# Moving the layer-norm scale-and-shift pass from ScalarE to VectorE in a linear-attention and ternary-FFN block on eight cores

## The chip, the cores and the metric

The kernel runs on one Trainium2 chip with all eight cores. Each core takes one of the eight sequences of the batch and runs the same program; the cores share nothing but the memory of the chip. The time of a run is the device time of the slowest core in microseconds (us).

## What is computed

Per sequence `x` of 4096 rows by 2048 columns:

```python
def ref(x):                                     # x: [8, 4096, 2048] f32
    x = x + attn(layernorm(x, eps=1e-5))
    return x + ffn(layernorm(x, eps=1e-5))

def attn(x):
    q, k, v = x @ Wq, x @ Wk, x @ Wv            # weights [2048, 2048]
    kvt = cumsum(k * v, axis=-2) * (sqrt(2048) / 4096)
    return (q * kvt) @ Wo.T

def ffn(x):                                     # inner width 8192
    h = gelu(bitlinear(x, w_fc))
    return bitlinear(h, w_proj)

def bitlinear(x, w):                            # eps 1e-6
    xn = layer_norm(x)
    return quant(xn) @ ternary(w).T             # w to {-1, 0, 1} * mean|w|
```

## The kernel before

The 4096 rows are worked off in eight tiles of 512 rows, one after the other; a tile is four blocks of 128 rows (`NBA = 4`). For each tile the program goes through these phases:

- `tile_load`: SyncE (SP) starts four loads of 1 MB, one block each, into `xb`.
- `phase_A` (L391 to L425): the first layer norm. For each block in turn: four BN_STATS (L398) and one BN_AGGR (L402) on VectorE, a square root on ScalarE (L405), a reciprocal (L409) and `nm1 = -mean * r1` (L411) on VectorE, then the scale-and-shift pass `xn = xb * r1 + nm1` over 128x2048 f32 to bf16 on ScalarE (L415). `transpose_block` (L356 to L370) then turns the block with 16 transposes on TensorE (L359) into two PSUM tiles `pt`, each of which VectorE copies into `xnT` (L366).
- `phase_B`: the K, V and Q products (L438), 768 matmuls of 512 columns, with weights streamed through the three slots of `wat` by SP.
- `phase_C`: the running sum of `k * v` and the product with `q`.
- `phase_D`: transposes of that product, the Wo product (L532) added into `xb` (L543), and then the second layer norm, block by block as in `phase_A`: L551, L556, L559 (square root), L563, L565 (times the weight scale), L568 (`nm2`), the scale-and-shift pass L572 on ScalarE, transposes and copies.
- `phase_E` and `phase_F`, twice (two blocks at a time): the 2048 to 8192 product (L596) with Gelu on ScalarE (L606), a third layer norm applied by VectorE in place on `h` in bf16 (L614 to L636), transposes of `h` (L656), and the 8192 to 2048 product (L682) with weights `wpj` that POOL's queue streams; then the result is added to `xb` (L701) and stored by POOL's queue.

In tile 0, `phase0_matrix` runs once before `phase_D` for `w_fc` and once behind it for `w_proj`: two passes over the weights on ScalarE (L274 for the mean of the absolute values, L312 and L316 for the signs), an addition on VectorE (L320) and stores by POOL's queue. Before it, POOL's queue converts Wk, Wv, Wq and Wo to bf16 in memory by DMA (L243).

The order of the work is the order in which the Python code emits it. `emit` appends each instruction to its engine's list with the waits on the semaphores of the engines or DMA slots that its inputs and outputs need; every engine works its list strictly in that order. So on VectorE the two copies L366 of a block stand ahead of the four BN_STATS of the next block, and a tile's 64 transposes on TensorE stand ahead of its first product L438 (or L596). `xn` has two halves, used by the blocks in turn.

Of the kernel before, what the change touches and what calls it, by code (L numbers as in the profile page):

```python
# [12 lines left out]
AF = mybir.ActivationFunctionType  # L13
ALU = mybir.AluOpType
# [3 lines left out]
D = 2048  # L18
# [112 lines left out]
def build_program(S, T, dbg=False):  # L131
# [41 lines left out]
    with contextlib.ExitStack() as es:  # L173
        E = es.enter_context
        xb = E(nc.sbuf_tensor("xb", [128, NBA * D], F32))
        xn = E(nc.sbuf_tensor("xn", [128, 2 * D], BF16))
# [19 lines left out]
        r1 = E(nc.sbuf_tensor("r1", [128, NBA], F32))  # L196
        r2 = E(nc.sbuf_tensor("r2", [128, NBA], F32))
        r3 = E(nc.sbuf_tensor("r3", [128, NBF], F32))
        nm1 = E(nc.sbuf_tensor("nm1", [128, NBA], F32))
        nm2 = E(nc.sbuf_tensor("nm2", [128, NBA], F32))  # L200
# [27 lines left out]
        emit, dma = bd.emit, bd.dma  # L228
# [110 lines left out]
        def xsl(i, b, e4=None):  # L339
            base = b * D  # L340
            if e4 is None:
                return xb[:, base:base + D]
            return xb[:, base + e4 * 512: base + (e4 + 1) * 512]
# [49 lines left out]
        def phase_A(i, t_xin):  # L393
            t_xnT = {}
            for b in range(NBA):
                pb = b % 2
                for c in range(4):
                    emit("ve", lambda e, _b=b, _c=c, _i=i: e.bn_stats(  # L398
                        stA[:, _b * 24 + _c * 6:_b * 24 + (_c + 1) * 6],
                        xsl(_i, _b, _c)),  # L400
                        rd=[("x", b, c)], wr=[("stA", b, c)], deps=[t_xin[b]])
                t_mv = emit("ve", lambda e, _b=b: e.bn_aggr(  # L402
                    mv1[:, 2 * _b:2 * _b + 2], stA[:, _b * 24:(_b + 1) * 24]),
                    rd=[("stA", b, cc) for cc in range(4)], wr=[("mv1", b)])
                t_sq = emit("act", lambda e, _b=b: e.activation(  # L405
                    r1[:, _b:_b + 1], mv1[:, 2 * _b + 1:2 * _b + 2], AF.Sqrt,
                    bias=np.float32(1e-5)),
                    rd=[("mv1", b)], wr=[("r1", b)], deps=[t_mv])
                t_r = emit("ve", lambda e, _b=b: e.reciprocal(  # L409
                    r1[:, _b:_b + 1], r1[:, _b:_b + 1]), wr=[("r1", b)], deps=[t_sq])  # L410
                t_nm = emit("ve", lambda e, _b=b: e.tensor_scalar(  # L411
                    nm1[:, _b:_b + 1], mv1[:, 2 * _b:2 * _b + 1], r1[:, _b:_b + 1],
                    -1.0, ALU.mult, ALU.mult),
                    rd=[("mv1", b), ("r1", b)], wr=[("nm1", b)], deps=[t_r])
                t_xn = emit("act", lambda e, _b=b, _pb=pb, _i=i: e.activation(  # L415
                    xn[:, _pb * D:(_pb + 1) * D], xsl(_i, _b), AF.Identity,
                    bias=nm1[:, _b:_b + 1], scale=r1[:, _b:_b + 1]),
                    rd=[("r1", b), ("nm1", b)] + [("x", b, ee) for ee in range(NED)],
                    wr=[("xa", pb)], deps=[t_nm, t_xin[b]])
                t_xnT.update({(b, hh): tk for hh, tk in transpose_block(  # L420
                    lambda _d, _pb=pb: xn[:, _pb * D + _d * 128:_pb * D + (_d + 1) * 128],
                    lambda _h, _b=b: xnT[:, _b * D + _h * 1024:_b * D + (_h + 1) * 1024],
                    [("xa", pb)], lambda _h, _b=b: [("xT", _b, _h)],
                    [t_xn]).items()})
            return t_xnT  # L425
# [87 lines left out]
        def phase_D(i, t_vhat):  # L513
            t_vT = {}
            for b in range(NBA):
                t_vT.update({(b, hh): tk for hh, tk in transpose_block(
                    lambda _d, _b=b: qv[:, _b * D + _d * 128:_b * D + (_d + 1) * 128],
                    lambda _h, _b=b: kv[:, _b * D + _h * 1024:_b * D + (_h + 1) * 1024],
                    [("qv", b, ee) for ee in range(NED)],
                    lambda _h, _b=b: [("kv", _b, 2 * _h), ("kv", _b, 2 * _h + 1)],  # L520
                    [t_vhat[(b, ee)] for ee in range(NED)]).items()})

            t_x1 = {}
            for e4 in range(NED):
                sl = next_wat()
                t_w = dma("sp", s_wat[sl], wat[:, sl * ND * 512:(sl + 1) * ND * 512],
                          wo_b4[e4], wr=[("wat", sl)], deps=[cast_toks["o"]])
                for b in range(NBA):
                    bank = next_pa()
                    tm = None  # L530
                    for d in range(ND):
                        tm = emit("pe", lambda e, _sl=sl, _b=b, _d=d, _bk=bank: e.matmul(  # L532
                            pa[_bk][:, :],
                            kv[:, _b * D + _d * 128:_b * D + (_d + 1) * 128],
                            wat_view(_sl)[:, _d, :],
                            start=(_d == 0), stop=(_d == ND - 1)),
                            rd=[("wat", sl), ("kv", b, 0), ("kv", b, 1),
                                ("kv", b, 2), ("kv", b, 3)] if d in (0, ND - 1) else (),
                            war=[("pa", bank)] if d == 0 else (),
                            wr=[("pa", bank)] if d == ND - 1 else (),  # L540
                            deps=[t_w, t_vT[(b, 0)], t_vT[(b, 1)]] if d == 0 else (),
                            inc=(d == ND - 1))
                    t_x1[(b, e4)] = emit("ve", lambda e, _b=b, _e=e4, _bk=bank, _i=i: e.tensor_tensor(  # L543
                        xsl(_i, _b, _e), xsl(_i, _b, _e), pa[_bk][:, :], ALU.add),
                        rd=[("pa", bank)], wr=[("x", b, e4)], deps=[tm])

            t_xqT = {}
            for b in range(NBA):
                pb = b % 2
                for c in range(4):  # L550
                    emit("ve", lambda e, _b=b, _c=c, _i=i: e.bn_stats(  # L551
                        stA[:, _b * 24 + _c * 6:_b * 24 + (_c + 1) * 6],
                        xsl(_i, _b, _c)),
                        rd=[("x", b, c)], wr=[("stA", b, c)],
                        deps=[t_x1[(b, c)]])
                t_mv = emit("ve", lambda e, _b=b: e.bn_aggr(  # L556
                    mv2[:, 2 * _b:2 * _b + 2], stA[:, _b * 24:(_b + 1) * 24]),
                    rd=[("stA", b, cc) for cc in range(4)], wr=[("mv2", b)])
                t_sq = emit("act", lambda e, _b=b: e.activation(  # L559
                    r2[:, _b:_b + 1], mv2[:, 2 * _b + 1:2 * _b + 2], AF.Sqrt,  # L560
                    bias=np.float32(1e-11), scale=np.float32(1.000001)),
                    rd=[("mv2", b)], wr=[("r2", b)], deps=[t_mv])
                t_r = emit("ve", lambda e, _b=b: e.reciprocal(  # L563
                    r2[:, _b:_b + 1], r2[:, _b:_b + 1]), wr=[("r2", b)], deps=[t_sq])
                t_rg = emit("ve", lambda e, _b=b: e.tensor_single_scalar(  # L565
                    r2[:, _b:_b + 1], r2[:, _b:_b + 1], thgf[:, 3:4], ALU.mult),
                    rd=[("fcthg",)], wr=[("r2", b)], deps=[t_r])
                t_nm = emit("ve", lambda e, _b=b: e.tensor_scalar(  # L568
                    nm2[:, _b:_b + 1], mv2[:, 2 * _b:2 * _b + 1], r2[:, _b:_b + 1],
                    -1.0, ALU.mult, ALU.mult),  # L570
                    rd=[("mv2", b), ("r2", b)], wr=[("nm2", b)], deps=[t_rg])
                t_a2 = emit("act", lambda e, _b=b, _pb=pb, _i=i: e.activation(  # L572
                    xn[:, _pb * D:(_pb + 1) * D], xsl(_i, _b), AF.Identity,
                    bias=nm2[:, _b:_b + 1], scale=r2[:, _b:_b + 1]),
                    rd=[("r2", b), ("nm2", b)] + [("x", b, ee) for ee in range(NED)],
                    wr=[("xa", pb)],
                    deps=[t_nm] + [t_x1[(b, ee)] for ee in range(NED)])
                t_xqT.update({(b, hh): tk for hh, tk in transpose_block(
                    lambda _d, _pb=pb: xn[:, _pb * D + _d * 128:_pb * D + (_d + 1) * 128],
                    lambda _h, _b=b: xqT[:, _b * D + _h * 1024:_b * D + (_h + 1) * 1024],  # L580
                    [("xa", pb)], lambda _h, _b=b: [("xT", _b, _h)],
                    [t_a2]).items()})
            return t_x1, t_xqT
# [243 lines left out]
```

How the kernel before makes its waits and increments, by code:

```python
        def op(eng, _waits=tuple(waits), _fn=fn, _inc=inc):  # L84
            for src, v in _waits:
                eng.wait_ge(src.sem, v)
            ins = _fn(eng)
            if _inc:
                ins.then_inc(mysem.sem, 1)
# [22 lines left out]
        def op(eng, _waits=tuple(waits), _dst=dst, _src=src, _kw=kw):  # L112
            for s, v in _waits:
                eng.wait_ge(s.sem, v)
            eng.dma_start(_dst, _src, **_kw).then_inc(slot.sem, 16)
# [10 lines left out]
    def raw_wait(self, stn, tok):  # L126
        src, v = tok
        self.st[stn].ops.append(lambda eng, _s=src, _v=v: eng.wait_ge(_s.sem, _v))
```

## Time and profile before

| what | value |
|---|---|
| median of two runs | 9220.04 us (8931.37 and 9508.7) |
| profiled execution, its own time | 8855.14 us |
| span of its slowest core (core 5) | 8853.6 us |
| spans of the eight cores | 8730.1 to 8853.6 us |
| busy: TensorE matmul, VectorE, ScalarE, GpSimd | 6182.6, 1822.5, 1255.8, 534.4 us |

The profile is one execution on the slowest core. A row of a timeline gives start, duration, engine, line of the kernel, operation, output and inputs, and in brackets how long the engine had been idle and what ended that. PE is TensorE's matmul, PEld its weight load, DVE is VectorE, ACT is ScalarE, POOL is GpSimd, and SPq and POOLq are the DMA queues of SyncE and GpSimd. A row that ends in x4 stands for four instructions in a row.

### The profile page before, as it was taken

The page shows a single profiled execution, that of the slowest core. Times are in us where ns is not written, and L with a number is a line of the kernel's source. Part 1 is how long each engine was busy: PE and PEld are TensorE (multiplying, and loading weights), DVE is VectorE, ACT ScalarE, POOL GpSimd, SP SyncE. Part 2 cuts the span into 40 slices and gives each one's busy share as a digit, 9 for nine tenths or more (in the row PEclk, how much of TensorE's full clock was granted, in tenths as well). Part 3 has the DMA queues.
Part 4 walks back from the last instruction along what each step waited for, and adds up shares of the span by engine and source line. Part 5 has one row for each costly group of instructions (what it writes and reads, how often), then busy time and mean ns, then how long its engine had stood idle before and what let it go on. Part 6 is the DMA issues. An engine that isn't in the chain of part 4 may idle for free.

```text
span 8853.6 us, 84827 instructions; the slowest of 8 cores (8730.1 to 8853.6 us)
## 1 busy us (share of the span) xinstructions
PE 6182.6 (70%) x30984; PEld 2918.2 (33%) x30984; DVE 1822.5 (21%) x2893; ACT 1255.8 (14%) x1217; POOL 534.4 (6%) x948
## 2 busy tenths in 40 slices
PE   2600200078797879788887888788888888889787
PEld 1200100034343434333443444343433344334333
DVE  1102201111222122212222222222221222122212
ACT  0146446610001000100010001000000000000100
POOL 0001000100000000010000000000000000000000
PEclk8855655589898989899999999899999999779889
DMA  8988768766534753465445543554356435553465
GB/s 147 196 264 217 192 214 237 210 230 267 197 127 181 276 209 114 176 258 203 162 171 228 219 171 157 209 233 181 134 209 247 186 118 214 214 200 125 188 238 191
DMA packets 260453, 1750.51 MB, mean 198 GB/s; under 512 B 22353, under 2 KB 104402, under 8 KB 104402
## 3 DMA queue, kind: packets, MB, share of 16 engines
q0 software_dynamic: 199424, 1174.47, 38.0%
q1 hardware_dynamic: 60626, 570.62, 19.0%
q8 instruction: 260, 4.26, 0.2%
q14 instruction: 143, 1.17, 0.0%
HBM read 1174.57 MB, written 100.66 MB: 144 GB/s over the span
## 4 chain that ended last, share of the span: by engine, by line
PE 58%; DMA 24%; issue 7%; DVE 6%; ACT 5%; DVEq 0%; ACTq 0%; POOL 0%; POOLq 0%; SPq 0%
PE pa L596 21%; PE pa L682 15%; PE pa L438 13%; DMA wpj<-wpj_b 10%; PE pa L532 5%; DMA h<-wfct 3%; DMA wfc_b<-h 2%; DMA wpj_b<-h 2%; DMA h<-wpjt 2%; PE pt L359 2%; ACT h L316 1%; ACT h L274 1%; DMA wat<-wfc_b 1%; DMA wv_b<-wvt 1%; DMA wq_b<-wqt 1%
## 5 line engine op out<-in xcount | busy, mean ns | idle before, releaser
L596 PE MATMUL pa<-wat,xnT 128*128 128x512 bf16 x8192 | 1828.9, 388 | 528.3 <-DMA wat<-wfc_b 528.1
L682 PE MATMUL pa<-wpj,hqT 128*128 128x512 bf16 x8192 | 1926.0, 394 | 301.9 <-DMA wpj<-wpj_b 193.6
L438 PE MATMUL pa<-wat,xnT 128*128 128x512 bf16 x6144 | 1344.6, 382 | 131.1 <-DMA wat<-wv_b 48.1
L596 PEld LDWEIGHTS pa<-wat,xnT 128*128 128x128 bf16 x8192 | 814.6, 100 | 1539.6 <-issue 672.4
L682 PEld LDWEIGHTS pa<-wpj,hqT 128*128 128x128 bf16 x8192 | 794.1, 100 | 1351.0 <-issue 639.6
L438 PEld LDWEIGHTS pa<-wat,xnT 128*128 128x128 bf16 x6144 | 605.1, 99 | 867.6 <-issue 154.8
L665 DVE COPY hqT<-pt 128x1024 bf16<-128x1024 bf16 x512 | 329.9, 685 | 1831.5 <-PE pt L656 1830.9
L614 DVE BATCH_NORM_STATS2 stH<-h 128x6 f32<-128x512 bf16 x512 | 331.0, 685 | 1731.8 <-ACT h L606 1731.8
L606 ACT ACTIVATE h<-pa 128x512 bf16<-128x512 f32 x512 | 305.8, 597 | 1427.9 <-PE pa L596 1427.8
L656 PE MATMUL pt<-cid,h 128*128 128x128 bf16 x4096 | 289.6, 226 | 283.8 <-DVE h L636 283.8
L359 PE MATMUL pt<-cid,xn 128*128 128x128 bf16 x1024 | 119.3, 309 | 516.7 <-ACT xn L415 278.6
L532 PE MATMUL pa<-wat,kv 128*128 128x512 bf16 x2048 | 443.3, 379 | 0.0
L115 POOL DMA_DIRECT2D wpj<-wpj_b x512 | 270.8, 529 | 2674.2 <-PE pa L682 1867.0
L656 PEld LDWEIGHTS pt<-cid,h 128*128 128x128 bf16 x4096 | 263.0, 101 | 353.7 <-issue 304.1
L115 POOL DMA_DIRECT2D wat<-wfc_b x256 | 135.7, 532 | 3781.8 <-PE pa L532 2036.7
L282 PE MATMUL pa<-gsum,coc 128*1 128x1 f32 x4 | 0.4, 163 | 478.1 <-DVE gsum L279 478.1
L359 PE MATMUL pt<-cid,qv 128*128 128x128 bf16 x512 | 40.0, 229 | 412.2 <-DVE kv L366 412.0
L274 ACT ACTIVATE h<-h 128x2048 bf16<-128x2048 f32 x128 | 244.5, 1910 | 559.0 <-DMA h<-wfct 444.7
L559 ACT ACTIVATE r<-mv 128x1 f32<-128x1 f32 x32 | 6.5, 203 | 2049.1 <-DVE mv L556 2049.1
L320 DVE TENSOR_TENSOR h<-h 128x2048 bf16<-128x2048 bf16 x128 | 156.8, 1225 | 639.5 <-ACT h L316 639.5
L359 PEld LDWEIGHTS pt<-cid,xn 128*128 128x128 bf16 x1024 | 104.1, 143 | 535.1 <-issue 535.1
L532 PEld LDWEIGHTS pa<-wat,kv 128*128 128x128 bf16 x2048 | 200.1, 98 | 239.7
(68 smaller groups left out, 2307.7 us busy)
## 6 DMA issues: line engine op xcount, KB each, us to landing
wat<-wfc_b POOLq DMA_DIRECT2D x256, 2048.0 KB, 7.5
wpj<-wpj_b POOLq DMA_DIRECT2D x512, 1024.0 KB, 4.6
h<-wfct SPq DMA_DIRECT2D x128, 1024.0 KB, 6.2
h<-wpjt SPq DMA_DIRECT2D x128, 1024.0 KB, 5.8
wat<-wk_b SPq DMA_DIRECT2D x32, 2048.0 KB, 14.4
wat<-wv_b SPq DMA_DIRECT2D x32, 2048.0 KB, 8.7
wat<-wq_b SPq DMA_DIRECT2D x32, 2048.0 KB, 9.5
wat<-wo_b SPq DMA_DIRECT2D x32, 2048.0 KB, 7.9
```

The costliest lines, as they stand in the source:

```text
L115: eng.dma_start(_dst, _src, **_kw).then_inc(slot.sem, 16)
L274: emit("act", lambda e, _s=sl, _j=j: e.activation(p0out(3), p0in(_s), AF.Abs, accum_out=gparts[:, _j:_j + 1]), rd=[(tag + "p0i", sl)] + p0 ...
L320: tC = emit("ve", lambda e, _o=oa: e.tensor_tensor(p0out(_o), p0out(_o), p0out(_o + 1), ALU.add), rd=[("p0o", ob)] + p0out_hkeys(ob), wr=[ ...
L359: tt = emit("pe", lambda e, _h=half, _d8=d8, _d=d: e.transpose(pt[_h][:, _d8 * 128:(_d8 + 1) * 128], src_fn(_d), c_id[:]), rd=src_keys if ...
L438: tm = emit("pe", lambda e, _sl=sl, _b=b, _d=d, _bk=bank: e.matmul(pa[_bk][:, :], xnT[:, _b * D + _d * 128:_b * D + (_d + 1) * 128], wat_v ...
L532: tm = emit("pe", lambda e, _sl=sl, _b=b, _d=d, _bk=bank: e.matmul(pa[_bk][:, :], kv[:, _b * D + _d * 128:_b * D + (_d + 1) * 128], wat_vi ...
L596: tm = emit("pe", lambda e, _sl=sl, _gb=gb, _d=d, _bk=bank: e.matmul(pa[_bk][:, :], xqT[:, _gb * D + _d * 128:_gb * D + (_d + 1) * 128], w ...
L606: t_h[(lb, e16)] = emit("act", lambda e, _lb=lb, _e=e16, _bk=bank: e.activation(h[:, _lb * FF + _e * 512:_lb * FF + (_e + 1) * 512], pa[_b ...
L614: emit("ve", lambda e, _lb=lb, _c=c: e.bn_stats(stH[:, _lb * 96 + _c * 6:_lb * 96 + (_c + 1) * 6], h[:, _lb * FF + _c * 512:_lb * FF + (_c ...
L656: tt = emit("pe", lambda e, _lb=lb, _g=g, _d8=d8: e.transpose(pt[_lb][:, _d8 * 128:(_d8 + 1) * 128], h[:, _lb * FF + _g * 1024 + _d8 * 128 ...
L665: t_hqT[lb] = emit("ve", lambda e, _lb=lb, _gp=gp: e.tensor_copy(hqT[:, (_lb * 2 + _gp) * 1024:(_lb * 2 + _gp + 1) * 1024], pt[_lb][:, :]) ...
L682: tok = emit("pe", lambda e, _lb=lb, _gp=gp, _dd=dd, _w=wsl, _d4=dd4, _ep=ep, _dp=dprime, _bk=bank: e.matmul(pa[_bk][:, :], hqT[:, (_lb * ...
```

## The change

The pass `xn = xb * r + nm` of the first two layer norms is issued to VectorE as one `tensor_scalar` with two per-partition operands, in place of one `activation` with the function Identity on ScalarE. Sizes, types and buffers stay the same: 128x2048 f32 in, bf16 out.

```diff
@@ phase_A
-                t_xn = emit("act", lambda e, _b=b, _pb=pb, _i=i: e.activation(
-                    xn[:, _pb * D:(_pb + 1) * D], xsl(_i, _b), AF.Identity,
-                    bias=nm1[:, _b:_b + 1], scale=r1[:, _b:_b + 1]),
+                t_xn = emit("ve", lambda e, _b=b, _pb=pb, _i=i: e.tensor_scalar(
+                    xn[:, _pb * D:(_pb + 1) * D], xsl(_i, _b),
+                    r1[:, _b:_b + 1], nm1[:, _b:_b + 1], ALU.mult, ALU.add),
                     rd=[("r1", b), ("nm1", b)] + [("x", b, ee) for ee in range(NED)],
                     wr=[("xa", pb)], deps=[t_nm, t_xin[b]])
@@ phase_D
-                t_a2 = emit("act", lambda e, _b=b, _pb=pb, _i=i: e.activation(
-                    xn[:, _pb * D:(_pb + 1) * D], xsl(_i, _b), AF.Identity,
-                    bias=nm2[:, _b:_b + 1], scale=r2[:, _b:_b + 1]),
+                t_a2 = emit("ve", lambda e, _b=b, _pb=pb, _i=i: e.tensor_scalar(
+                    xn[:, _pb * D:(_pb + 1) * D], xsl(_i, _b),
+                    r2[:, _b:_b + 1], nm2[:, _b:_b + 1], ALU.mult, ALU.add),
                     rd=[("r2", b), ("nm2", b)] + [("x", b, ee) for ee in range(NED)],
                     wr=[("xa", pb)],
```

On VectorE, phase A of tile 1 begins behind the last addition of the tile before (L701, `xb` plus the PSUM tiles `pa`). Before, its rows for the first block and the start of the second are these (`stA`, `mv`, `r` and `nm` are the statistics, `pt` the transposed block in PSUM):

```order
L701 TENSOR_TENSOR xb<-xb,pa 128x512 x4
L398 BN_STATS stA<-xb 128x6 x4
L402 BN_AGGR mv<-stA 128x2
L409 RECIPROCAL r<-r 128x1
L411 TENSOR_SCALAR nm<-mv,r 128x1
L366 COPY xnT<-pt 128x1024 x2
```

After the change the same place on VectorE reads:

```order
L701 TENSOR_TENSOR xb<-xb,pa 128x512 x4
L398 BN_STATS stA<-xb 128x6 x4
L402 BN_AGGR mv<-stA 128x2
L409 RECIPROCAL r<-r 128x1
L411 TENSOR_SCALAR nm<-mv,r 128x1
L415 TENSOR_SCALAR xn<-xb,r,nm 128x2048
L366 COPY xnT<-pt 128x1024 x2
```

The pass stands between the instruction that makes its operand and the copies of the same block; nothing else on VectorE changes its place, and the rows of TensorE are the same in both kernels.

On ScalarE, phase D of tile 0 stands between the last signs of `w_fc` (L316) and the first pass over `w_proj` (L274). Before:

```order
L316 ACTIVATE h<-h,thgf 128x2048
L559 ACTIVATE r<-mv 128x1
L572 ACTIVATE xn<-xb,nm,r 128x2048
L559 ACTIVATE r<-mv 128x1
L572 ACTIVATE xn<-xb,nm,r 128x2048
L559 ACTIVATE r<-mv 128x1
L572 ACTIVATE xn<-xb,nm,r 128x2048
L559 ACTIVATE r<-mv 128x1
L572 ACTIVATE xn<-xb,nm,r 128x2048
L274 ACTIVATE h,gparts<-h 128x2048 x64
```

After the change ScalarE has at that place:

```order
L316 ACTIVATE h<-h,thgf 128x2048
L559 ACTIVATE r<-mv 128x1 x4
L274 ACTIVATE h,gparts<-h 128x2048 x64
L312 ACTIVATE h<-h,thgp 128x2048
L316 ACTIVATE h<-h,thgp 128x2048
```

The four passes are gone from ScalarE's list, and the first L274 stands directly behind the fourth square root.

## Rows read from the trace of the kernel before

**Rows 1.** Page, part 4: shares of the chain that ended last, by engine.
```profile
PE 58%; DMA 24%; issue 7%; DVE 6%; ACT 5%; DVEq 0%; ACTq 0%; POOL 0%; POOLq 0%; SPq 0%
```

**Rows 2.** Groups by line: busy us, mean ns | idle before, releaser.
```profile
L359 PE MATMUL pt<-cid,xn 128*128 128x128 bf16 x1024 | 119.3, 309 | 516.7 <-ACT xn L415 278.6 <-ACT xn L572 238.2
...
L572 ACT ACTIVATE xn<-xb,nm,r 128x2048 bf16<-128x2048 f32 x32 | 67.0, 2094 | 38.0 <-DVE nm L568 38.0
L415 ACT ACTIVATE xn<-xb,nm,r 128x2048 bf16<-128x2048 f32 x32 | 67.0, 2094 | 27.4 <-DVE nm L411 25.5 <-DMA xb<-x 1.9
```

**Rows 3.** Timeline, phase A of tile 2, second block and the start of the third.
```profile
3301.97 0.21 DVE L411 TENSOR_SCALAR nm<-mv,r 128x1 f32<-128x1 f32 x1
3302.39 2.09 ACT L415 ACTIVATE xn<-xb,nm,r 128x2048 bf16<-128x2048 f32 x1 [0.79 <-DVE nm L411]
...
3304.84 1.86 PE L359 MATMUL pt<-cid,xn 128*128 128x128 bf16 x16 [7.08 <-ACT xn L415]
3305.95 0.69 DVE L366 COPY xnT<-pt 128x1024 bf16<-128x1024 bf16 x1 [3.77 <-PE pt L359]
3306.81 0.69 DVE L366 COPY xnT<-pt 128x1024 bf16<-128x1024 bf16 x1 [0.16 <-PE pt L359]
3307.42 2.46 DVE L398 BATCH_NORM_STATS2 stA<-xb 128x6 f32<-128x512 f32 x4
```

**Rows 4.** Timeline, first and last block with such a pass, of 64.
```profile
46.86 0.21 DVE L411 TENSOR_SCALAR nm<-mv,r 128x1 f32<-128x1 f32 x1
...
49.57 1.86 PE L359 MATMUL pt<-cid,xn 128*128 128x128 bf16 x16 [49.57 <-ACT xn L415]
...
8233.57 0.21 DVE L568 TENSOR_SCALAR nm<-mv,r 128x1 f32<-128x1 f32 x1
...
8236.50 1.86 PE L359 MATMUL pt<-cid,xn 128*128 128x128 bf16 x16 [7.46 <-ACT xn L572]
```

**Rows 5.** Timeline, third layer norm in tile 3: its pass on VectorE, then the transposes.
```profile
3733.86 0.21 DVE L630 TENSOR_SCALAR nm<-mv,r 128x1 f32<-128x1 f32 x1
3734.18 2.98 DVE L636 TENSOR_SCALAR h<-h,r,nm 128x2048 bf16<-128x2048 bf16 x4
...
3735.14 1.01 PE L656 MATMUL pt<-cid,h 128*128 128x128 bf16 x8 [4.18 <-DVE h L636]
```

**Rows 6.** Groups by line, VectorE: the nearest instructions to the new one.
```profile
L320 DVE TENSOR_TENSOR h<-h 128x2048 bf16<-128x2048 bf16 x128 | 156.8, 1225 | 639.5 <-ACT h L316 639.5
...
L636 DVE TENSOR_SCALAR h<-h,r,nm 128x2048 bf16<-128x2048 bf16 x128 | 95.4, 807 | 3.5
...
L398 DVE BATCH_NORM_STATS2 stA<-xb 128x6 f32<-128x512 f32 x128 | 78.8, 678 | 38.7 <-DMA xb<-x 38.7
...
L630 DVE TENSOR_SCALAR nm<-mv,r 128x1 f32<-128x1 f32 x32 | 6.8, 214 | 3.4
```

**Rows 7.** Timeline, tile 0: weight conversion and first product; end of phase D.
```profile
62.27 1.10 POOL L115 DMA_DIRECT2D wk_b<-wkt  x1 [34.71 <-DMA wk_b<-wkt]
...
114.86 15.33 PE L438 MATMUL pa<-wat,xnT 128*128 128x512 bf16 x61 [36.26 <-DMA wat<-wk_b]
...
1147.89 0.20 ACT L559 ACTIVATE r<-mv 128x1 f32<-128x1 f32 x1 [5.86 <-DVE mv L556]
...
1151.26 1.90 ACT L274 ACTIVATE h<-h 128x2048 bf16<-128x2048 f32 x1
...
1159.47 1.91 ACT L274 ACTIVATE h<-h 128x2048 bf16<-128x2048 f32 x1 [4.13 <-DMA h<-wpjt]
```

**Rows 8.** Phase A of tile 1: timeline, and landing times of transfers touching `xb`, then `wat`.
```profile
2384.51 3.51 SPq L115 DMA_DIRECT2D xb<-x  x2
2388.27 1.72 SPq L115 DMA_DIRECT2D wat<-wk_b  x3
...
2397.84 2.46 DVE L398 BATCH_NORM_STATS2 stA<-xb 128x6 f32<-128x512 f32 x4
...
2415.03 1.36 PE L438 MATMUL pa<-wat,xnT 128*128 128x512 bf16 x3
DMA to landing us min/median/max: 4.5/7.0/8.0
DMA to landing us min/median/max: 14.4/18.8/22.8
```

**Rows 9.** Windows of core 5, tiles 5 and 6: PE, PEld, DVE, ACT, POOL busy, clock, DMA.
```profile
6065.00:6980.00 915.00, 762.13 (x3873) 361.05 (x3872) 207.68 (x345) 62.54 (x88) 52.94 (x100) 0.93 0.50 193
6980.00:7944.00 964.00, 820.15 (x3873) 377.96 (x3872) 207.60 (x344) 62.54 (x88) 52.94 (x100) 0.86 0.48 183
```

## The prediction

> **What bounds the kernel now.** I read the page's chain of waits first. TensorE holds 58% of it, DMA 24%, VectorE 6% and ScalarE 5% [rows 1]. So the change can touch only a small part, and the question is whether ScalarE's part is this pass. The groups by line say where TensorE stands still for it: in front of the transposes of `xn` it was idle for 516.7 us, and all of that was ended by the two passes L415 and L572 on ScalarE [rows 2]. The timeline of one block shows why nothing covers it [rows 3]: `nm` is made on VectorE, ScalarE runs the pass for 2.09 us, TensorE transposes for 1.86 us, VectorE copies twice, and only then the next block's statistics start (3307.42). VectorE sat idle for 3.77 us in front of the first copy, although the next block's statistics could have been computed then, because the copies stand ahead of them in its list. The four blocks of a phase run one behind another, and the products wait for all four. A microsecond cut out of a block is therefore a microsecond cut out of the tile, in phase A and in phase D.
>
> **What the change removes.** I take the stretch from the end of `nm` to the first transpose, since all that changes lies in it. In the block shown it runs from 3302.18 to 3304.84, 2.66 us: 0.21 us from VectorE to ScalarE, 2.09 us of pass, 0.36 us from ScalarE to TensorE [rows 3]. I took the same stretch in all 64 blocks; the first has 2.50 us (47.07 to 49.57) and the last 2.72 us (8233.78 to 8236.50) [rows 4], they reach from 2.45 to 3.04, and the mean is 2.69 us.
>
> **What it adds.** The stretch becomes: VectorE's own step from `nm` to the pass, the pass, and the step to TensorE. The kernel already has that chain, in the third layer norm [rows 5]: from the end of `nm` at 3734.07 to the start of the pass is 0.11 us, and from the end of the first pass (3734.18 + 0.81) to the first transpose 0.15 us. So the new stretch is 0.26 us plus the duration T of the pass. The steps are short because one change of engine falls away.
>
> T has no row: no instruction of VectorE here reads f32 in such length from SBUF with one tensor. From below, L636 is the same operation with the same two operands and the same output, with half the input bytes, and takes 0.807 us [rows 6]; I see no reason for f32 to be quicker. From above, four BN_STATS read exactly these 2048 f32 elements in 2.46 us in all [rows 3], at 678 ns per 512 [rows 6]. Between them I lean on L636, the nearest row. The same operation on a single column takes 0.214 us [rows 6], so 0.593 us of the 0.807 goes with the elements; if that part doubles with the input bytes, T = 0.214 + 2 x 0.593 = 1.40 us.
>
> The Trainium skill, "VectorE: DVE Perf Modes", section on the perf-mode tier table, gives f32 `tensor_scalar` in SBUF two elements a cycle and 1227 ns at 2048 elements. By that figure, as an estimate, a block would save about 0.17 us more than by mine and the forecast would be some 10 us lower. No row here shows an f32 pass of that kind, so the trace can neither bear it out nor deny it.
>
> **The sum.** The new stretch is 0.26 + 1.40 = 1.66 us, so a block saves 2.69 - 1.66 = 1.03 us. Tiles 1 to 7 have 56 such blocks: 57.7 us. In tile 0, phase A is free of charge, since its transposes are over by 79 us and the first product waits for converted weights until 114.86 [rows 7]. In phase D of tile 0 three blocks save 3.1 us; and for the fourth, ScalarE, which sets the pace there, goes straight from the last square root (end 1148.09) to the passes over `w_proj`, which now begin at 1151.26: 3.2 us more, since they are held by loads that each pass sets free (1159.47 waits for DMA) [rows 7]. Together 57.7 + 3.1 + 3.2 = 64 us. From the profiled execution's 8855.1 that makes 8791 us, 0.7% less. Against the two runs shown the same share would give 8867 from 8931 and 9153 from the median of 9220: the execution that I sum against lies 4% below that median, so the range has to reach up there.
>
> **What could be late next.** Blocks 2 and 3 of a tile are loaded while phase A runs. In tile 1, where the landings are the slowest, SP starts the two loads within 3.51 us from 2384.51 and they land within 8.0 us, so block 2 by 2392.5 and block 3 by 2395.7; block 2 is wanted at 2397.84 now and about 2 us sooner after the change [rows 8]. The spare is 3 us. The first weight loads start at 2388.27 and the last of three lands at about 2412.5 at the latest; the first product, which needs only the first of them, moves from 2415.03 to about 2411 [rows 8]. Neither becomes the end of a wait. Behind the new pass on VectorE stand only the block's own copies, which wait for its transposes anyway. TensorE waits for VectorE where it waited for ScalarE. On ScalarE nothing is queued that could start earlier, but for tile 0's passes over `w_proj`, already counted. No edit moves a DMA.
>
> A rule that speaks against the change is in the Trainium skill, "SBUF — State Buffer", section "Who interferes with whom": a VectorE instruction in a two-port mode and GpSimd shut each other out, DMA issues of GpSimd's queue among them. First the rows: of POOL's issues, one in tile 0 (62.27, 1.10 us long) could fall beside a moved pass [rows 7]. By the rule, as an estimate, it would be late by one pass at most, 1.4 us, and the sum would be 8792. No row of before can show this meeting.
>
> **The rivals.**
> - *T is 2.46 us, the rate of the statistics.* The stretch is then 2.72 us against 2.69, so tiles 1 to 7 lose 2 us and tile 0 gives 3 back: 8854 us, no gain at all. For it speaks that the only f32 rows on VectorE run at that rate [rows 6]; against it, that they are other operations, and that a plain bf16 addition of two tensors needs 1225 ns for the same number of elements, half of it [rows 6].
> - *T is 0.81 us, as with bf16 input.* The stretch is 1.07 us, a block saves 1.62 us: 56 x 1.62 + 3 x 1.62 + 3.2 = 99 us, so 8756 us. Twice the bytes speak against it.
> - *The granted clock gives the gain back, and more.* Place: the products of late tiles on the slowest core. With the same 3873 matmuls, core 5 needed 915 us for tile 5 and 964 us for tile 6, where the granted clock was 0.86 in place of 0.93 [rows 9]. Such a tile costs 49 us. If TensorE, standing still for less time, were granted the lower clock in two more tiles, the result would be 8791 + 98 = 8889 us, slower than before; it decides from 64/49, between one and two such tiles. Against it: tile 6 had the same pauses as tile 5, so no row ties the clock to them.
> - *The change does nothing because the pauses are covered.* The 516.7 us in front of the transposes speak against it [rows 2], and I give it no chance of its own.
>
> **How the numbers follow.** I give the forecast (8791) 0.72, no gain (8854) 0.12, the clock (8889) 0.07, the bf16 rate (8756) 0.05, and 0.04 to what I have not thought of. The forecast with the bounds of T alone spans 8755 to 8855. Below, a profile in which no core meets the slow tile would be some 49 us shorter, which puts the low end at 8700. Above, the time may be told by runs like those before, whose median shifted by my share is 9153: the high end is 9150. Within 2% is about what a measurement of this kernel can tell from no change. All the cases above lie within it, and faster or slower by more would need a gain of 177 us or a loss of that size; for the unknown I leave 0.03 and 0.04, and 0.93 for the same.
>
> **What would show each step.** In the profile of the changed kernel L415 and L572 should stand under VectorE with a mean near 1400 ns (between 807 and 2460); the stretch from `nm` to the transposes should be 1.66 us where it was 2.69; the idle time in front of those transposes should fall from 516.7 by about 66 us; ScalarE's busy time should fall by the 134 us of the two groups [rows 2]; and the first L274 of `w_proj` should follow the fourth square root directly. The forecast is wrong if T is over 2.4 us, if the statistics of block 2 wait for a load, if the first L438 of a tile waits for `wat`, or if tiles grow longer with a lower granted clock.

## The result and the profile after

The changed kernel takes 0.9936 of the time of the kernel before, with a 95% interval of 0.9913 to 0.996; a second measurement on another occasion gave 0.9939 (0.9861 to 1.0016). That is faster by 0.6%; the second measurement alone would not tell it from no change. The medians of all runs are 9041 us after and 8981 us before (40 and 39 runs) and stand the other way round, because they contain executions in which a whole die ran at a lower granted clock; the ratio leaves those out. The profiled execution after took 8719.25 us.

The groups by line of the changed kernel, which answer to [rows 2] and [rows 6]:

```profile
L359 PE MATMUL pt<-cid,xn 128*128 128x128 bf16 x1024 | 119.4, 310 | 454.0 <-DVE xn L415 248.0 <-DVE xn L572 206.0
...
L366 DVE COPY xnT<-pt 128x1024 bf16<-128x1024 bf16 x128 | 88.6, 692 | 98.2 <-PE pt L359 98.2
...
L572 DVE TENSOR_SCALAR xn<-xb,r,nm 128x2048 bf16<-128x2048 f32 x32 | 43.1, 1346 | 3.5
L415 DVE TENSOR_SCALAR xn<-xb,r,nm 128x2048 bf16<-128x2048 f32 x32 | 43.1, 1346 | 3.5
```

The pass is on VectorE and takes 1.346 us where it took 2.094 us on ScalarE. TensorE's idle time in front of the transposes fell from 516.7 to 454.0 us, by 62.7 us; on the eight cores it was 513.3 to 517.1 us before and is 450.5 to 454.1 after. VectorE's own idle time in front of the copies fell from 254.2 to 98.2 us, most of all because VectorE now works the pass in that time. The pass as such has not gone off the path; the path's piece is shorter.

The timeline of the changed kernel, phase A of tile 2, second block, to be read against [rows 3]:

```profile
3293.27 0.21 DVE L411 TENSOR_SCALAR nm<-mv,r 128x1 f32<-128x1 f32 x1
...
3301.27 0.21 DVE L411 TENSOR_SCALAR nm<-mv,r 128x1 f32<-128x1 f32 x1
3301.59 1.35 DVE L415 TENSOR_SCALAR xn<-xb,r,nm 128x2048 bf16<-128x2048 f32 x1
3303.19 1.87 PE L359 MATMUL pt<-cid,xn 128*128 128x128 bf16 x16 [6.13 <-DVE xn L415]
3304.31 0.69 DVE L366 COPY xnT<-pt 128x1024 bf16<-128x1024 bf16 x1 [1.37 <-PE pt L359]
3305.16 0.69 DVE L366 COPY xnT<-pt 128x1024 bf16<-128x1024 bf16 x1 [0.16 <-PE pt L359]
3305.77 2.46 DVE L398 BATCH_NORM_STATS2 stA<-xb 128x6 f32<-128x512 f32 x4
```

From the end of `nm` (3301.48) to the first transpose are 1.71 us: 0.11 to the pass, 1.35 of pass, 0.25 to TensorE. The mean of all 64 blocks is 1.71 us too, with the same three parts. The chain is the same as before, only with another engine in the middle, and the block's period from `nm` to `nm` is 8.00 us.

In tile 0 the passes over `w_proj` now start directly behind the fourth square root, as in this timeline of phase D (compare [rows 7]):

```profile
1160.88 0.20 ACT L559 ACTIVATE r<-mv 128x1 f32<-128x1 f32 x1 [8.11 <-DVE mv L556]
1161.02 1.91 ACT L274 ACTIVATE h<-h 128x2048 bf16<-128x2048 f32 x1
```

The profiled executions differ by 136 us, much more than the change. Most of the rest goes with the granted clock, the share of TensorE's full clock that the profile shows as granted: for the same 30984 matmuls TensorE was busy for 6182.6 us before and 6099.1 us after. Before, core 5 had a tile at a granted clock of 0.86 [rows 9], while after tiles 1 to 7 of the profiled core are all at 0.92 or 0.93. The windows of the changed kernel, two tiles on core 7 (columns as in [rows 9]), with the granted clock at 0.93 in each:

```profile
5098.00:6000.00 902.00, 761.57 (x3872) 361.48 (x3872) 218.12 (x352) 45.80 (x80) 52.95 (x100) 0.93 0.51 196
6000.00:6903.00 903.00, 763.20 (x3872) 361.84 (x3872) 218.92 (x354) 45.77 (x80) 52.95 (x100) 0.93 0.51 196
```

### The profile page after: what moved, and what is told of

The parts are those of the page before. It is cut to its first block, busy times and chain, and to the rows that moved or that the text cites. A ratio compares the mean times of both kernels' runs of the same rounds, so it can differ in the third digit from the quotient of the medians.

```text
span 8717.7 us, 84539 instructions; the slowest of 8 cores (8676.9 to 8717.7 us)
## 1 busy us (share of the span) xinstructions
PE 6099.1 (70%) x30984; PEld 2898.5 (33%) x30984; DVE 1909.1 (22%) x2957; ACT 1121.7 (13%) x1153; POOL 534.4 (6%) x948
## 4 chain that ended last, share of the span: by engine, by line
PE 57%; DMA 25%; DVE 7%; issue 7%; ACT 4%; DVEq 0%; POOL 0%; POOLq 0%; ACTq 0%; SPq 0%
PE pa L596 21%; PE pa L682 14%; PE pa L438 14%; DMA wpj<-wpj_b 10%; PE pa L532 5%; DMA h<-wfct 3%; DMA wfc_b<-h 2%; DMA wpj_b<-h 2%; DMA h<-wpjt 2%; PE pt L359 2%; ACT h L316 2%; ACT h L274 1%; DMA wat<-wfc_b 1%; DMA wk_b<-wkt 1%; DMA wv_b<-wvt 1%
## 5 line engine op out<-in xcount | busy, mean ns | idle before, releaser
L596 PE MATMUL pa<-wat,xnT 128*128 128x512 bf16 x8192 | 1796.1, 383 | 525.2 <-DMA wat<-wfc_b 525.2
L682 PE MATMUL pa<-wpj,hqT 128*128 128x512 bf16 x8192 | 1880.4, 387 | 297.2 <-DMA wpj<-wpj_b 197.5
L438 PE MATMUL pa<-wat,xnT 128*128 128x512 bf16 x6144 | 1343.8, 382 | 137.3 <-DMA wat<-wv_b 47.4
L359 PE MATMUL pt<-cid,xn 128*128 128x128 bf16 x1024 | 119.4, 310 | 454.0 <-DVE xn L415 248.0
L274 ACT ACTIVATE h<-h 128x2048 bf16<-128x2048 f32 x128 | 244.4, 1909 | 588.0 <-DMA h<-wfct 471.9
```

Of the source, the lines that this page charges most:

```text
L274: emit("act", lambda e, _s=sl, _j=j: e.activation(p0out(3), p0in(_s), AF.Abs, accum_out=gparts[:, _j:_j + 1]), rd=[(tag + "p0i", sl)] + p0 ...
L359: tt = emit("pe", lambda e, _h=half, _d8=d8, _d=d: e.transpose(pt[_h][:, _d8 * 128:(_d8 + 1) * 128], src_fn(_d), c_id[:]), rd=src_keys if ...
L596: tm = emit("pe", lambda e, _sl=sl, _gb=gb, _d=d, _bk=bank: e.matmul(pa[_bk][:, :], xqT[:, _gb * D + _d * 128:_gb * D + (_d + 1) * 128], w ...
L682: tok = emit("pe", lambda e, _lb=lb, _gp=gp, _dd=dd, _w=wsl, _d4=dd4, _ep=ep, _dp=dprime, _bk=bank: e.matmul(pa[_bk][:, :], hqT[:, (_lb * ...
```

## The experiments

Two theories were tried. The **chain theory**: a block's steps run one behind another because of VectorE's order, so the time follows the length of the chain, whichever engine works it. The **engine theory**: VectorE is the better place for the pass, and the gain is the engine's. A third possibility was that the gain came from elsewhere, as from the clock. The clean number in all of them is TensorE's idle time in front of the transposes of `xn` (516.7 us before, 454.0 after), since it differs by only 4 us between the eight cores of either kernel's profile. Groups by line are those of the slowest core, as on the page.

**Four passes in place of one.** Each moved pass is issued four times, with the same output, in phase A (shown) and in phase D:

```diff
+                for _rep in range(4):
+                    t_xn = emit("ve", lambda e, _b=b, _pb=pb, _i=i: e.tensor_scalar(
...
```

> The changed kernel with each moved pass issued four times over, with the same output. Chain theory (what stands in a block's chain is paid in full): three more passes of 1.346 us and three more steps of about 0.1 us on VectorE make each block 4.34 us longer; 60 blocks on the path (28 in phase A of tiles 1 to 7, 32 in phase D) give +260 us, so the ratio to the kernel before is about 0.9936 + 0.0296 = 1.023, and the stretch from nm to the first transpose goes from 1.71 to 6.05 us. Rival (the pass is partly covered, the gain came from the clock or from elsewhere): less than 130 us more, ratio below 1.009. The rule that a VectorE pass shuts out GpSimd's DMA issues would show as POOL issues longer than 0.53 us in phases A and D.

The groups by line of this kernel:

```profile
L416 DVE TENSOR_SCALAR xn<-xb,r,nm 128x2048 bf16<-128x2048 f32 x128 | 173.0, 1351 | 14.5 <-DVE xn L416 0.9
...
L359 PE MATMUL pt<-cid,xn 128*128 128x128 bf16 x1024 | 119.3, 309 | 736.6 <-DVE xn L416 389.9 <-DVE xn L574 346.8
```

TensorE's idle time rose by 282.6 us against the changed kernel, 4.42 us in each of 64 blocks, where 4.34 was expected. The length of the phases says the same. From the end of the product ahead of a phase A or D to the start of the product behind it, tiles 1 to 7 took 36.7 to 37.2 us before, 33.0 to 33.3 after and 50.4 to 50.8 us here, all on core 7. A microsecond put into the pass is paid in full there, so the pass is on the path, uncovered, also after the change. The profiled execution took 9041 us; no interval came of these runs, so the expected ratio of 1.023 is neither confirmed nor refuted.

**The pass in two halves, on VectorE.** The first eight transposes wait for the first half alone:

```diff
-                t_xn = emit("ve", ... xn[:, _pb * D:(_pb + 1) * D], xsl(_i, _b), ...
+                for hf in range(2):
+                    t_xn[hf] = [emit("ve", ... xn[:, _pb * D + _h * 1024:_pb * D + (_h + 1) * 1024], ...
```

> The changed kernel with each pass cut into two of 128x1024, the first eight transposes waiting for the first half alone. Two numbers of one operation (0.214 us at 1 column, 1.346 us at 2048) put 1024 columns at 0.78 us if the cost is a fixed part plus 0.553 ns per column. Chain theory: the first transposes start 0.11 + 0.78 + 0.25 = 1.14 us behind nm in place of 1.71, the second eight do not wait, the block's period falls by 0.57 us and the time by 34 us against the changed kernel: ratio to the kernel before about 0.990. Rival (a fixed cost of the operation larger than its 0.214 us, so that two halves are much longer than one pass): half a pass at 0.9 us or more, gain under 25 us, ratio 0.991 or above.

```profile
L359 PE MATMUL pt<-cid,xn 128*128 128x128 bf16 x1024 | 119.4, 309 | 420.0 <-DVE xn L417 231.2 <-DVE xn L577 188.7
...
L417 DVE TENSOR_SCALAR xn<-xb,r,nm 128x1024 bf16<-128x1024 f32 x64 | 49.5, 815 | 3.4
L577 DVE TENSOR_SCALAR xn<-xb,r,nm 128x1024 bf16<-128x1024 f32 x64 | 49.1, 809 | 3.5
```

These groups by line show half a pass at 0.81 us, between the two expectations, and the idle time 34.0 us lower than in the changed kernel. That is 0.53 us in each of 64 blocks where 0.57 was expected in 60; that both come to 34 us is chance. The ratio to the kernel before was 0.9853 (0.9811 to 0.9895), lower than the 0.990 expected. The idle time alone, 96.7 us below the kernel before, would make it 0.989, which lies within the interval.

**The pass in two halves, on ScalarE.** The same edit on the kernel before:

> The kernel before, pass on ScalarE, each pass cut into two of 128x1024, the first eight transposes waiting for the first half alone. ScalarE's rows of 512 and 2048 columns (597 and 1910 ns) give 0.855 ns per column, so half of the 2.094 us pass takes about 1.22 us. Chain theory (only the length of the chain counts, not the engine): first transposes at 0.21 + 1.22 + 0.36 = 1.8 us behind nm, the second eight at about 3.0 where they stood at 3.6; a block saves 0.65 us, phase A goes from 35.0 to about 32.4 us and phase D from 36.3 to about 33.7, two thirds of what the move to VectorE gave (31.2 and 32.3). Rival (the gain is VectorE's as such): phases A and D stay at 35.0 and 36.3.

```profile
L359 PE MATMUL pt<-cid,xn 128*128 128x128 bf16 x1024 | 129.5, 307 | 468.5 <-ACT xn L417 250.6 <-ACT xn L577 209.5 <-PE pt L359 2.8
...
L417 ACT ACTIVATE xn<-xb,nm,r 128x1024 bf16<-128x1024 f32 x64 | 75.9, 1232 | 26.0 <-DVE nm L411 26.0
```

By these groups two halves on ScalarE are longer in sum than one pass (2.46 against 2.09 us), and the idle time still fell by 48.2 us. That overstates the gain, since the transposes' own busy time grew from 119.3 to 129.5 us, as their second eight now start 0.44 us behind the last of the first eight, where it was 0.11. The phases A and D tell it better: on core 7 they took 34.3 to 35.0 us in tiles 1 to 7, in the mean 2.3 us less than before, some three fifths of the 3.9 us that the change gave, where two thirds were expected. The engine theory expected nothing here. It rests on one execution, without an interval.

**The copies behind the next block's statistics, pass on ScalarE.** In the kernel before, VectorE's copies of a block are emitted behind the statistics and `nm` of the next block; no instruction is added or made shorter:

```diff
-                t_xnT.update({(b, hh): tk for hh, tk in transpose_block(
+                if pend:
+                    pb_, cp = pend.pop()
+                    t_xnT.update({(pb_, hh): tk for hh, tk in cp().items()})
+                pend.append((b, transpose_block(
...
-                    [t_xn]).items()})
+                    [t_xn], late=True)))
```

> The kernel before, pass on ScalarE as it was, but VectorE's two copies of a block moved behind the statistics and nm of the next block. Chain theory (the pass cost time because VectorE stood still behind it, by the order of its list): the period of a block becomes VectorE's own list, statistics 2.46 + 0.36, the square root's round 0.5, reciprocal and nm 0.6 to 0.9, copies 1.5: 5.4 us in phase A and 5.8 us in phase D where it was 9.0 and 9.3. Three of four blocks save 3.5 us, in 15 phases 158 us, less up to 3 us in each of 7 phases A if the statistics of block 2 now wait for their load: 137 to 158 us, ratio to the kernel before 0.982 to 0.985, faster than the moved pass. Rival (VectorE is the better engine for the pass, order or not): not better than the moved pass's 0.9936.

The second measurement of the same kernel, beside the changed one:

> The same kernel as the one with the pass on ScalarE and the copies behind the next block's statistics, run a second time beside the changed kernel. Chain theory: ratio to the kernel before 0.976 to 0.985, and lower than the changed kernel's. Rival: the first result was an accident of its runs, ratio at 0.99 or above.

> The changed kernel once more, beside the reordered versions on one chip. Both theories: ratio to the kernel before 0.991 to 0.996, stretch from nm to the first transpose 1.71 us, phases A and D at 31.2 and 32.3 us.

In the changed kernel's second profile the stretch from `nm` to the first transpose was again 1.71 us in the mean.

Timeline of the reordered kernel with the pass on ScalarE, first measurement, core 2, phase A of tile 2 (L426 is the pass, L409 the statistics, L374 the copies):

```profile
3261.76 2.47 DVE L409 BATCH_NORM_STATS2 stA<-xb 128x6 f32<-128x512 f32 x4 [1.98 <-DMA xb<-x]
...
3265.27 0.21 DVE L422 TENSOR_SCALAR nm<-mv,r 128x1 f32<-128x1 f32 x1
3265.40 1.28 DVE L374 COPY xnT<-pt 128x1024 bf16<-128x1024 bf16 x2
3265.80 2.09 ACT L426 ACTIVATE xn<-xb,nm,r 128x2048 bf16<-128x2048 f32 x1 [0.90 <-DVE nm L422]
3266.59 2.46 DVE L409 BATCH_NORM_STATS2 stA<-xb 128x6 f32<-128x512 f32 x4
...
3270.09 0.21 DVE L422 TENSOR_SCALAR nm<-mv,r 128x1 f32<-128x1 f32 x1
```

While ScalarE runs the pass, VectorE copies the block before and computes the next statistics; the period from `nm` to `nm` is 4.82 us, where 5.4 was expected. The first row shows the new wait that was expected: the statistics of the third block stand 1.98 us for the load of `xb`. The groups by line of the same run (core 5):

```profile
L359 PE MATMUL pt<-cid,xn 128*128 128x128 bf16 x1024 | 119.4, 309 | 322.5 <-ACT xn L426 187.3 <-ACT xn L589 86.9 <-DVE stA L568 43.1
...
L409 DVE BATCH_NORM_STATS2 stA<-xb 128x6 f32<-128x512 f32 x128 | 78.9, 679 | 57.3 <-DMA xb<-x 57.3
```

The idle time fell by 194.2 us, three times what the change gave, with the slower pass (the idle time is 315.9 to 336.0 us on the eight cores of this profile). The ratio was 0.977 (0.973 to 0.9811), and 0.9792 (0.9763 to 0.982) the second time, beside 0.9939 (0.9861 to 1.0016) for the changed kernel. The engine theory falls with this run.

**The same order with the pass on VectorE.** The same edit on the changed kernel:

> The changed kernel, pass on VectorE, with the copies moved in the same way (in front of the next block's pass). Chain theory: the pass is now 1.35 + 0.1 us more on the engine that sets the period, 6.9 us in phase A and 7.2 us in phase D; against the kernel before three of four blocks save 2.1 us and the last about 1 us, 7.3 us in each of 15 phases, 110 us: ratio about 0.988, slower than the same order with the pass on ScalarE by some 40 us. Rival (VectorE is the better engine, order or not): at least as fast as the ScalarE version in this order, by the 1 us that its shorter pass saves in each block.

```profile
3263.38 0.21 DVE L422 TENSOR_SCALAR nm<-mv,r 128x1 f32<-128x1 f32 x1
3263.51 1.28 DVE L374 COPY xnT<-pt 128x1024 bf16<-128x1024 bf16 x2
3264.70 1.34 DVE L429 TENSOR_SCALAR xn<-xb,r,nm 128x2048 bf16<-128x2048 f32 x1
3265.96 2.46 DVE L409 BATCH_NORM_STATS2 stA<-xb 128x6 f32<-128x512 f32 x4
...
3269.45 0.21 DVE L422 TENSOR_SCALAR nm<-mv,r 128x1 f32<-128x1 f32 x1
```

In this timeline (core 4, phase A of tile 2) VectorE works without a gap from the copies through the pass to the statistics, and the period is 6.07 us, where 6.9 was expected. It is 1.25 us longer than with the pass on ScalarE, because the pass of 1.34 us now stands on the engine that sets the period. The group by line gives the sum for the whole kernel (core 3):

```profile
L359 PE MATMUL pt<-cid,xn 128*128 128x128 bf16 x1024 | 119.4, 310 | 375.8 <-DVE xn L429 215.0 <-DVE xn L592 160.8
```

That is 140.9 us below the kernel before, but 53 us above the same order with the pass on ScalarE, or 45 us in the mean of the eight cores (40 expected). Phase D of tiles 1 to 7 took 27.3 to 27.6 us on core 7, and 23.4 to 23.7 us with the pass on ScalarE. In an order that keeps both engines at work, the edit under study is a loss. These runs gave no interval; what is shown is shown by the profile.

**One of the two copies on ScalarE too.** In the reordered kernel with the pass on ScalarE, the second copy of each block becomes an `activation` on ScalarE:

> The kernel with the pass on ScalarE and the copies behind the next block's statistics, and now the second copy of each block on ScalarE too. Chain theory (in that order VectorE's list sets the period of a block): VectorE's list loses 0.85 us in three of four blocks, ScalarE's has 2.1 + 0.2 + about 1.1 us a block and stays below it; phases A and D each fall by up to 2.5 us against that version, 15 phases give up to 38 us, less what phase A waits for the load of block 2. Rival (ScalarE, the load or the transposes set the period there): under 10 us, or longer phases.

```profile
L359 PE MATMUL pt<-cid,xn 128*128 128x128 bf16 x1024 | 119.4, 309 | 310.3 <-ACT xn L429 140.9 <-ACT xn L592 79.0 <-DVE stA L412 49.9
L412 DVE BATCH_NORM_STATS2 stA<-xb 128x6 f32<-128x512 f32 x128 | 78.9, 679 | 68.5 <-DMA xb<-x 68.5
```

By these groups the idle time is 12 us lower than in the first run of the reordered kernel, and VectorE's wait for the load of `xb` grew from 57.3 to 68.5 us. The ratio, 0.9825 (0.9761 to 0.9889), is not better than the 0.9792 of the kernel without this edit beside it. The expected 38 us did not come, and the load is only a part of the reason. Phase D does not wait for it, and it became only 1.3 us shorter (22.0 to 22.4 us on core 7) where up to 2.5 was expected. Two timelines of phase D of tile 2, core 5, show why, without the copy on ScalarE and with it:

```profile
3560.38 0.21 DVE L585 TENSOR_SCALAR nm<-mv,r 128x1 f32<-128x1 f32 x1
3560.51 1.28 DVE L374 COPY xnT<-pt 128x1024 bf16<-128x1024 bf16 x2
...
3565.52 0.21 DVE L585 TENSOR_SCALAR nm<-mv,r 128x1 f32<-128x1 f32 x1
```

```profile
3548.08 0.21 DVE L588 TENSOR_SCALAR nm<-mv,r 128x1 f32<-128x1 f32 x1
3548.21 0.68 DVE L374 COPY xnT<-pt 128x1024 bf16<-128x1024 bf16 x1
...
3552.62 0.21 DVE L588 TENSOR_SCALAR nm<-mv,r 128x1 f32<-128x1 f32 x1
```

Two copies in a row take 1.28 us and one takes 0.68, so the second is worth 0.60 us of the period (5.14 and 4.54 us), not the 0.85 expected. How much of the rest the load takes in phase A stays open, since no run took its wait away.

## Why the prediction was right in its mechanism and wrong in its number

- **The number.** The step that failed is the base of the sum. The sum took its 64 us off "the profiled execution's 8855.1", while the two runs shown for this kernel had taken 8931.37 and 9508.7 us, with a median of 9220. The prediction saw that the execution "lies 4% below that median" and that the same share gives 9153 us against it, used this to stretch the range to 9150, and still gave 0.72 to 8791. Against the median shown, 8791 is 4.7% less, a change that was never in the sum. In place of this base the runs showed a kernel before that takes 8765 to 9544 us, with a median of 8981, and a changed kernel with a median of 9041 us, 250 us above the forecast. The change itself was 0.6% less where 0.7% was forecast: 0.0064 x 8855 = 57 us in place of 64, with an interval of 35 to 77. So the amount was right and the time that it was taken from was not, and the range held the median of 9041 only because it had been stretched.
- **The bound.** That nothing covers the pass was right: three more passes cost 4.42 us a block.
- **The duration T.** 1.40 us was forecast, 1.346 measured. Doubling the part of L636 that goes with the elements came close by luck in part, since the parts were cut wrongly and the errors go against each other. From 2048 and 1024 columns (1346 and, in the mean of the two groups, 812 ns), if the time is linear between them, a column costs 0.521 ns, where the prediction's parts give 0.579, and the rest is 0.278 us, not the 0.214 us of a single column.
- **The step to TensorE.** It was set to 0.15 us from [rows 5] and measured 0.25 us in the mean of 64 blocks; why it is longer here than in the third layer norm stays open. A pass that was 0.05 us shorter than forecast hid half of this. So a block saves 2.69 - 1.71 = 0.98 us in place of 1.03, 0.75 of it in the pass (2.09 to 1.35) and 0.23 in the steps around it. With 56 blocks, three more in tile 0 and its 3.2 us, the sum becomes 61 us in place of 64.
- **Tile 0.** ScalarE went straight on to `w_proj`, as predicted, and its busy time fell by 134.1 us, as predicted too. What the 3.2 us were worth in the end could not be told, since tile 0's waits for weights vary more than that (in front of L274 the idle time was 588.0 us after and 559.0 before).
- **What could be late next.** In tiles 1 to 7 of the changed kernel neither the statistics waited for `xb` nor the first product for `wat`. The spare of 3 us for block 2 was about right: on core 7 its load landed 2.7 to 4.0 us before the statistics began. The reordered kernels want it some 7 us sooner (5.4 us after the first block's `nm`, where it was 12.5 in the changed kernel) and wait for it.
- **The rivals.** A pass of 2.46 or 0.81 us is ruled out by the row of 1346 ns. The clock gave nothing back in the profiled execution, where it is 0.861 or 0.862 on every core. That does not show that the change keeps it up: in the changed kernel's second profile tile 6 of cores 0 and 1 took 957 us at a granted clock of 0.86 or 0.87, and tile 6 of cores 4 and 5 had taken 953 and 964 us before at the same. Such a tile comes with either kernel.
- **What the prediction did not ask.** It noted that VectorE idled 3.77 us in front of the first copy by the order of its list, and stopped there. That idle time, not the pass, was the larger piece: giving VectorE the next statistics to do in it was worth three times the change.

## What to carry to other kernels

Before a step is moved to a faster engine, look at what the slower engine's time keeps waiting: if the other engine is idle only by the order of its own list, reorder that list first, and then ask again where the step belongs; here the answer turned round. A step in a serial chain is worth its duration plus its two changes of engine, and that can be estimated from a chain that the kernel already has (here 0.10 us too low). And a forecast in microseconds needs the base that the result will be told in, not the one that the profile happens to have.

## What the runs showed of the hardware

The moved pass and DMA issues of GpSimd's queue do hold each other up. In the changed kernel it happened in tile 0 only, where weight conversions are issued beside phase A. These are timelines of the changed kernel on core 3 and on core 6:

```profile
62.97 1.34 DVE L415 TENSOR_SCALAR xn<-xb,r,nm 128x2048 bf16<-128x2048 f32 x1
63.16 1.85 POOL L115 DMA_DIRECT2D wk_b<-wkt  x1 [35.61 <-DMA wk_b<-wkt]
```

```profile
62.59 1.10 POOL L115 DMA_DIRECT2D wk_b<-wkt  x1 [35.42 <-DMA wk_b<-wkt]
63.02 1.72 DVE L415 TENSOR_SCALAR xn<-xb,r,nm 128x2048 bf16<-128x2048 f32 x1
```

On core 3 the pass came first and the issue took 1.85 us where it takes 1.10; on core 6 the issue came first and the pass took 1.72 us where it takes 1.34. This agrees with the Trainium skill, "SBUF — State Buffer", section "Who interferes with whom", that whichever of the two issues first gets the shared ports and the other is blocked. The later one lost less than what was left of the earlier one here, 0.75 of 1.15 us and 0.38 of 0.67 us. The starts in the trace do not always tell which came first: in the kernel with four passes an issue on core 5 starts 0.10 us ahead of a pass, and yet the issue took 2.15 us and the pass its usual 1.35. The price, 0.75 us at most on one issue of the changed kernel, is within the 1.4 us that the prediction allowed for it.

VectorE's slope from half and whole passes is 0.521 ns a column; ScalarE's from its own two (1232 and 2094 ns) is 0.842 ns. So, if both are linear between the two lengths, VectorE takes f32 to bf16 with two per-partition operands at 1.6 times ScalarE's rate. The Trainium skill, "VectorE: DVE Perf Modes", section on the perf-mode tier table, gives f32 `tensor_scalar` at 2048 elements in SBUF as 1227 ns. The pass as a whole took 1346 ns, 10% more, and the measurement decides.
